# Cross-attention and look-up FFN on eight cores: x normalised ahead of the mask rows, table work and first transfer moved

## The edit

On DVE, x of batch 0 is normalised before `mask_high`; `mask_low` moves behind the first `take_rows`; `table_scale` moves behind the last cut of the first projections; the mask columns are copied ahead of the eight maxima. In the ring, the transposed mask is filled ahead of the steps instead of last, so its place in PSUM is freed before step 1. The DMA of the first maxima (`max_rows(…, 0)`) is issued by ScalarE between the two takes of the second stacks instead of by SyncE behind the loads of the spread words and of x. Four zero matmuls behind the `ks` stack become three behind the mask entry, and five are added behind the last entry of `FIRST`.

```diff
-WARM, KEEP = 26, 4
+WARM, KEEP = 26, (3, 5)
@@ first_entries
-    return ([("q", 0, 0), ("k", 0, 0), ("qs", 0, 0), ("ks", 0, 0)] + steps
-            + [("ks", 0, 1), ("max", 0, 0), ("qs", 0, 1), ("mask", 0, 0)])
+    return ([("q", 0, 0), ("k", 0, 0), ("qs", 0, 0), ("ks", 0, 0), ("mask", 0, 0)] + steps
+            + [("ks", 0, 1), ("max", 0, 0), ("qs", 0, 1)])
@@ sync
             load_rows(1)
-            max_rows(sp, 0)
             stack(0, 2, 0)
@@ scalar
             take_stack(("ks", 0, 1))
+            max_rows(act, 0)
             raise_part(("q", 0, 1))
@@ vector
             norm_stats(0)
+            normalise(0)
             mask_high()
-            normalise(0)
-            mask_low()
             dve.wait_ge(bias_in, 16)
             take_rows(0, 0, 0, "q")
-            table_scale()
+            mask_low()
             cut_high(("q", 0, 0), 0)
...
             cut_low(dve, ("k", 0, 0), 1)
+            table_scale()
             table_picked()
             take_rows(0, 0, 1, "k")
             table_parts()
             table_diagonals()
+            full(("mask", 0, 0))
+            dve.tensor_copy(mcol[:].rearrange("p b j -> p (b j)"), place_of(("mask", 0, 0))[:, 0:B * 4]
+                            ).then_inc(ring_out, 1)
             for n in range(QTURNS):
                 maxima(0, n)
             take_max(0, 0)
             take_v(0, 0, 0)
             take_rows(0, 0, 1, "q")
-            full(("mask", 0, 0))
-            dve.tensor_copy(mcol[:].rearrange("p b j -> p (b j)"), place_of(("mask", 0, 0))[:, 0:B * 4]
-                            ).then_inc(ring_out, 1)
@@ tensor
-                if e == ("ks", 0, 0):
-                    keep_warm(KEEP)
+                if e == ("mask", 0, 0):
+                    keep_warm(KEEP[0])
...
+            keep_warm(KEEP[1])
             pe.wait_ge(hold_out, len(HELD))
```

## The computation

```python
# x, ctx: (16, 256, 512); mask: (16, 1, 512); 16 heads of 16
x = x + xattn(layernorm(x), ctx, mask)
x = x + ffn(layernorm(x))

def xattn(target, source, mask):
    q = Wq @ target + bq; k = Wk @ source + bk; v = Wv @ source + bv
    dot = einsum('bhdt,bhds->bhts', q, k) / 4
    m = mask[:, :, :, None] * mask[:, :, None, :]
    dot = m * dot - (1 - m) * 1e6
    return einsum('bhts,bhds->bhdt', softmax(dot) * m, v)

def ffn(x):                       # weights are lut[idx], a table of 16 values
    h = silu(x @ lut[gate_idx].T) * (x @ lut[up_idx].T)
    return h @ lut[down_idx].T
```

## The kernel as it stood

| what | value |
|---|---|
| time, median of 3 runs | 306.91 us (306.48 to 306.99) |
| time of the profiled execution | 307.45 us |
| its span on the slowest core (core 3) | 305.6 us |
| spans of the eight cores, 0 to 7 | 304.6, 301.0, 302.7, 305.6, 303.0, 299.2, 304.7, 302.7 us |
| PE busy | 277.6 us (91%) |
| DVE / ACT / POOL busy | 197.6 / 149.3 / 75.7 us |
| granted TensorE clock of core 3, mean | 0.978 |

### Its profile

How to read it: one execution, slowest core, us unless ns; L and a number is a source line. 1 busy time by engine, 2 the same in 40 slices (tenths; PEclk the granted TensorE clock), 3 DMA queues, 4 the chain that set the end, 5 groups by cost and what they waited for, 6 DMA issues and landing times.

```text
span 305.6 us, 6155 instructions; the slowest of 8 cores (299.2 to 305.6 us)
## 1 busy us (share of the span) xinstructions
PE 277.6 (91%) x2452; PEld 144.1 (47%) x2452; DVE 197.6 (65%) x333; ACT 149.3 (49%) x221; POOL 75.7 (25%) x112
## 2 busy tenths in 40 slices
PE   8598858889889999899899998989999999999996
PEld 3254324323243533323333333233688944888855
DVE  6378786898868786986989865880166480344401
ACT  1145443566549557888788788857411102111100
POOL 7375020240333203737124611124024000000000
PEclk9899967999999999999999999999999999999999
DMA  5734974654357755589948486421121101000001
GB/s 135 209 101 141 350 195 110 197 185 160 120 169 221 213 198 191 161 235 325 306 123 245 175 256 230 155 74 52 38 74 44 61 0 36 34 2 1 2 30 40
DMA packets 23132, 42.75 MB, mean 140 GB/s; under 512 B 4716, under 2 KB 6964, under 8 KB 23104
## 3 DMA queue, kind: packets, MB, share of 16 engines
q1 hardware_dynamic: 16420, 27.75, 28.9%
q0 software_dynamic: 5024, 13.69, 15.1%
q10 hardware_dynamic: 1660, 0.93, 1.0%
HBM read 16.84 MB, written 2.51 MB: 63 GB/s over the span
## 4 chain that ended last, share of the span: by engine, by line
PE 60%; DVE 13%; issue 10%; ACT 4%; DMA 4%; SPq 1%; POOL 1%; ACTq 1%; DVEq 0%; POOLq 0%
PE ps_j L1161 11%; PE ps_u L1318 9%; PE ps_d L1335 8%; PE ps_g L1318 8%; PE ps_o L1229 6%; PE ps_s L1169 5%; DVE mx L895 5%; PE ps_t L1169 4%; DVE onehot L906 4%; PE ps_s L1146 3%; DMA spread<-words 2%; ACT probs L751 2%; PE ps_s L1141 2%; ACT w L758 1%; DMA qs<-mt 1%
## 5 line engine op out<-in xcount | busy, mean ns | idle before, releaser
L895 DVE TENSOR_REDUCE mx<-ps_s 128x2 f32<-128x1024 f32 x64 | 76.8, 1221 | 16.7 <-PE ps_s L1169 16.6
L751 ACT ACTIVATE probs<-ps_t 128x1024 f32<-128x1024 f32 x64 | 65.5, 1024 | 35.1 <-PE ps_t L1169 34.1
L1161 PE MATMUL ps_j<-onehot,diag 128*32 128x512 fp8e4 (+1 forms) x1056 | 69.1, 382 | 4.4 <-ACT w L758 2.2
L906 DVE TENSOR_SCALAR onehot<-spread,bits 128x1024 uint32<-128x1024 uint32 (+1 forms) x66 | 48.2, 767 | 7.9 <-DMA spread<-words 7.7
L758 ACT ACTIVATE w<-ps_j 128x512 f16<-128x512 f32 (+1 forms) x66 | 39.1, 592 | 16.1 <-PE ps_j L1161 14.0
L1161 PEld LDWEIGHTS ps_j<-onehot,diag 128*32 128x32 f16 x1056 | 22.3, 96 | 42.1 <-ACT w L758 15.9
L568 POOL DMA_DIRECT2D idx_sb<-idx x33 | 21.4, 648 | 78.2 <-ACT words L425 78.1
L1169 PE MATMUL ps_t<-qs,ks 64*128 64x512 f32 x128 | 30.4, 470 | 5.9 <-DMA qs<-mt 3.5
L800 ACT ACTIVATE sil<-ps_g,scales 128x256 f32<-128x256 f32 (+1 forms) x22 | 10.5, 476 | 49.2 <-PE ps_g L1318 46.1
L1229 PE MATMUL ps_o<-probs,vt 128*17 128x512 f32 x256 | 34.1, 608 | 0.0
L1318 PE MATMUL ps_u<-xt,w 128*128 128x256 f16 (+1 forms) x264 | 32.4, 273 | 0.9 <-DVE hf L1105 0.9
(11 more groups left out here) (139 smaller groups left out, 230.3 us busy)
## 6 DMA issues: line engine op xcount, KB each, us to landing
spread<-words SPq DMA_DIRECT2D x64, 256.0 KB, 4.5
idx_sb<-idx POOLq DMA_DIRECT2D x32, 256.0 KB, 4.4
qs<-qp SPq DMA_DIRECT2D x12, 128.0 KB, 4.0
ks<-kp SPq DMA_DIRECT2D x12, 128.0 KB, 3.3
xn<-x SPq DMA_DIRECT2D x2, 512.0 KB, 5.6
cm<-ctx SPq DMA_DIRECT2D x2, 512.0 KB, 7.7
num<-o_sb SPq DMA_DIRECT2D x32, 32.0 KB
rows<-x POOLq DMA_DIRECT2D x4, 256.0 KB, 3.8
```

The source lines that it names most:

```text
L751: act.activation(probs[:, g % 2, 2 * pp:2 * pp + 2, :], ps_t[:], ACT.Exp, scale=0.25).then_inc(exp_done, 1)
L895: dve.tensor_reduce(mx[:, s % 2, col:16:8], place_of(("step", b, n)), X, ALU.max).then_inc(ring_out, 1)
L906: ins = dve.tensor_scalar(onehot[:, k % 2, t, :, 0:n], half, (3, 1)[t], bits16[:].bitcast(U32), (ALU.logical_shift_left, ALU.logical_shift ...
L1161: ins = pe.matmul(ps_j[Q * g:Q * g + Q, 0:wide], diag[:, part, e, :], ones[:, e // 2:2 * wide:2], start=e == 0, stop=e == LQ - 1)
```

## On the chip

Change in run time: -0.52%.

| | before | after |
|---|---|---|
| time, median | 307.3 us, 20 executions (306.91 when the prediction was made) | 306.38 us, 20 executions |
| ratio to before | | 0.9948, 95% interval 0.9923 to 0.9973 |
| profiled execution | 307.45 us, slowest span 305.6 | 304.26 us, slowest span 302.5 |
| spans, cores 0 to 7 | 304.6, 301.0, 302.7, 305.6, 303.0, 299.2, 304.7, 302.7 | 300.2, 302.4, 300.7, 299.4, 302.5, 298.0, 301.0, 300.1 |

The kernel became 0.5% faster: 1.6 us (0.0052 of 307.3), between 0.8 and 2.4. 6 us had been forecast. The profiled execution of after is one of its fastest. Over 19 executions the mean of all cores' spans was 301.6 us and the mean of the slowest core's 303.9.

The account below looks back on a forecast made before the run. The prediction took the first 40 us, a ramp of waits across DVE, ACT and PE, to shift the rest, since PE is busy from then on. For the slowest core 4 + 2 = 6 us, giving 301.0 us, range 298.5 to 304.5.

Parts of the forecast that it names:

- The first scores come about 4 us nearer for the slowest core: In the ramp, normalising x before the mask rows starts the key projection at the context's landing; first scores about 4 us nearer.
- their shorter spans (1 to 6 us): Other cores had their mask earlier and gain less in front, but started from spans 1 to 6 us shorter.
- The table work lies inside a wait of ACT: In the ramp, the moved table work costs DVE the same and lies inside a wait of ACT.
- The transfer of the first maxima keeps its length: The first maxima reach their transfer 4 us earlier; it had held PE until 40.32, 4.8 us after its issue.
- Five zero matmuls hold the clock, worth 2 us: They fill about 1.1 us of a 2.6 us gap; a held clock saves about 2.5 us up to 49, counted as 2.
- ACT's issuing the transfer costs nothing: The first maxima's transfer, issued by ACT, is delayed by nothing of note.

## Looking back

### Why the prediction was wrong

The direction was right and the size was not: 6 us were forecast, 301.0 us with a range of 298.5 to 304.5, and the change gave 1.6 us. The forecast was the sum of two terms read from one core: 4 us for first scores that come nearer, and 2 us for a clock that holds. The main cause of the small gain is that the first term was worth half as much on the mean of the eight cores, and the second almost nothing. On that mean the first scores came 2.0 us nearer, of which 1.2 us were left at the first exponential, and from the first to the fifth exponential they took 13.7 us instead of 13.8. That adds up to 1.3 us, and the mean span over repeated executions fell by 1.4 (303.0 to 301.6).

**The first scores come about 4 us nearer for the slowest core: the step that failed.** It was reasoned that x waited behind the late mask, and that the key projection could then start as soon as the context landed. Core 3, from which this was read, did just that: its key projection went from 16.39 to 11.39 us, its first scores from 24.50 to 20.05, and its span from 305.6 to 299.4. With that reordering alone, in the kernel before, the ramp was as fast and the kernel took 306.5 us (ratio 0.9958). So the mechanism was right. But the mask's data land at another time on each core. Only on three of eight cores did they land so late that the first projection also ran at half clock; one core gained 0.4 us and one lost 0.5, as on these the bias and the key weight set the start. The prediction had seen that other cores gain less and took their shorter spans (1 to 6 us) for cover. They were not: cores that had gained 0.4 and 1.0 us at the first scores now end last (302.5 and 302.4 us). The time is that of the slowest of eight cores, and core 3 had just drawn a late mask.

**The table work lies inside a wait of ACT: wrong, by 0.4 us.** Moved behind the last cut, it stands in front of a DVE step that ACT needs. ACT waits 0.48 us for it on core 3, and from the first step on the query rows to the first scores the mean core took 8.29 us instead of 7.85 (7.86 with the reordering of x and mask alone). The traces show this; no run put the table work back alone.

**The transfer of the first maxima keeps its length: wrong, small in this sum, large in what it leaves.** The 4.8 us from its issue to the scores were carried over unchanged. They were no property of the transfer but went with the bulk in front of it: the spreading of the look-up words, the load of the second batch's x and index loads. That bulk did not become less when the ramp became shorter. On core 3 the wait grew from 4.76 to 5.97 us, on the mean of cores the issue-to-exponential time from 5.90 to 6.24, and with the reordering alone to 6.90. In the trace of the changed kernel no packet of it starts on core 3 for 3.9 us after the issue. With 512 KB of bulk moved behind it the mean fell to 5.05 us; with a second spread of words moved as well it fell to 3.68, the first exponential came 4.1 us earlier than in the kernel before (38.95 to 34.82), and the kernel took 303.8 us (ratio 0.9887). This is the wait to remove next: it is 2.6 us longer than it needs to be (6.24 less 3.68).

**Five zero matmuls hold the clock, worth 2 us: wrong twice.** They end 2.9 us before the scores on core 3, and all eight cores still fell to half clock, for 3.4 to 10.2 us. The Trainium skill, "TensorE: Matmul & The Clock Gate", section "What's actually happening", puts it as "the default state is throttled, and activity releases the throttle"; the trace agrees that the clock goes with activity: on core 3 PE was busy for 0.95 us of the four from 34 to 38, and the clock was 0.50 from 41 to 45. The price was too high as well. Matmul times at both clocks had been summed as if PE set this stretch alone, but DVE, which makes the maxima, is busy for 3.8 us of 4 there. Two cores of the kernel with both bulk loads late held the clock through this stretch; they took 12.65 us from the first to the fifth exponential, against 13.7 on the mean of the changed kernel, so by these two the clock is worth about 1 us. More zeros did not get it: with 16 instead of 5 behind the ramp the fall was only put off, to between 38 and 49 us on every core, on five cores the zeros themselves set the first exponential, and the kernel took 308.6 us (1.0006).

**ACT's issuing the transfer costs nothing: right.** With SyncE as issuer the time was 306.0 us (0.9954, against 0.9948 for the change), the same within the intervals. It brought nothing either.

**What the prediction did not look for.** The change made PE's wait before the first scores longer (0.33 to about 0.9 us) and put three zero matmuls there instead of four. In the traces of the changed kernel and of its variants that kept the three zeros, 8 of 40 cores fell to half clock at about 22 us (in the kernel before and with the reordering alone 0 of 16). The one in the changed kernel issued its maxima at 35.51 us, the other seven between 30.36 and 31.78, which took 0.5 us from the mean gain at the issue. It did not end late for that (300.7 us, the mean being 300.5): its transfer went behind the bulk and the exponential followed in 3.65 us. In three of the four variants such a core was the slowest. With seven zeros 0 of 8 lost the clock there, at 305.1 us (0.9905); how much of the time that is was not separated from the scatter.

### What to carry to other kernels

A gain on the path of the slowest core in one trace is bounded by what the other cores have to gain; read the landing of the late input on every core before pricing it. A duration from issue to landing is not a property of a small transfer: look which bulk was queued before it and is still to be moved, since an earlier issue only makes the transfer wait longer for that, while moving bulk that nobody needs yet behind it shortens the wait. Before pricing a lost clock, check that no other engine is as busy in the same stretch; here DVE was, and a clock held through the stretch gave about 1 us of the 2 that PE's own times had promised. And when work is moved off one engine's path, check who waits for the step that it now stands in front of.

### What the runs showed of the hardware

A transfer of 36 small packets on a queue of its own (ACT's) started no packet for 3.9 us while 1.56 MB of two other queues passed at a share of 1.0 of the 16 engines. It started 1.2 to 1.3 us after the issue in three other cases: at a share of 0.44, at 0.81 when it was issued behind most of the bulk, and at 1.05 when only 0.49 MB passed before it. So the amount ahead of it went with the delay, and a full share alone did not. The issuing engine, ACT or SyncE, made no difference on the mean (6.24 and 6.01 us to the exponential).

The clock fell at about 22 us on single cores although all cores had nearly the same gap of 0.9 us some two microseconds earlier, and did not fall there on any of 24 cores with a gap of 0.33 us or none. The same kernel so has cores with and without the loss, and each loss lasts 6.8 or 10.2 us at that place.
